# Twelve of sixteen pair token tiles as three products of float32r halves

**Trace summary.** How to read it: one execution, slowest core, us unless ns; L and a number is a source line. 1 busy time by engine, 2 the same in 40 slices (tenths; PEclk the granted TensorE clock), 3 DMA queues, 4 the chain that set the end, 5 groups by cost and what they waited for, 6 DMA issues and landing times.

```text
span 419.7 us, 9980 instructions
## 1 busy us (share of the span) xinstructions
PE 407.2 (97%) x3721; PEld 341.7 (81%) x3721; DVE 325.4 (78%) x884; ACT 259.4 (62%) x504; POOL 179.9 (43%) x261
## 2 busy tenths in 40 slices
PE   6999899999999999989999999999999999999996
PEld 5989899999999999864777766678766876886786
DVE  0477699889798978746799988999999888773652
ACT  1134545466556664579766886678988879265561
POOL 2256434355666465660065535455335442630100
PEclk9899999999999999999999999999999999999999
DMA  7898898777978964314785763224555463203102
GB/s 214 265 234 236 224 220 217 184 176 189 215 182 205 193 178 105 64 39 116 197 227 133 244 198 105 91 67 77 77 92 148 139 133 77 72 6 75 48 21 73
DMA packets 83986, 60.38 MB, mean 144 GB/s; under 512 B 67491, under 2 KB 73484, under 8 KB 83939
## 3 DMA queue, kind: packets, MB, share of 16 engines
q1 hardware_dynamic: 83939, 59.76, 57.5%
HBM read 35.57 MB, written 7.94 MB: 104 GB/s over the span
## 4 chain that ended last, share of the span: by engine, by line
PE 76%; DVE 8%; POOL 5%; ACT 4%; issue 3%; DMA 2%; SPq 1%; DVEq 0%; ACTq 0%; POOLq 0%
PE bank L592 12%; PE bank L820 8%; PE bank L822 8%; PE bank L821 8%; PE bank L796 5%; PE bank L800 5%; PE bank L797 5%; PE bank L799 5%; PE bank L798 5%; PE bank L893 2%; PE bank L650 2%; PE bank L653 2%; DVE x L1334 2%; DMA xa_sb<-in_xa 1%; POOL v L1162 1%
## 5 line engine op out<-in xcount | busy, mean ns | idle before, releaser
L1488 DVE SCALAR_TENSOR_TENSOR glo<-g,up,ghi 128x512 f16<-128x512 f32 (+2 forms) x108 | 81.8, 777 | 31.8 <-ACT ghi L1026 31.6
L820 PE MATMUL bank<-w2hi,ghi 128*128 128x192 f16 (+2 forms) x414 | 101.9, 246 | 0.4 <-ACT ghi L1026 0.4
L821 PE MATMUL bank<-w2lo,ghi 128*128 128x192 f16 (+2 forms) x414 | 101.8, 246 | 0.0
L822 PE MATMUL bank<-w2hi,glo 128*128 128x192 f16 (+2 forms) x414 | 101.8, 246 | 0.0
L1017 ACT ACTIVATE g<-bank,b_sb,down 128x512 f32<-128x512 f32 (+2 forms) x108 | 81.3, 763 | 32.2 <-PE bank L800 28.4
L1026 ACT ACTIVATE ghi<-g,up 128x512 f16<-128x512 f32 (+2 forms) x108 | 76.1, 709 | 0.0
L592 PE MATMUL bank<-wtok_sb,xa_sb 128*128 128x192 f32 x384 | 69.8, 332 | 1.9 <-DMA xa_sb<-in_xa 1.9
L592 PEld LDWEIGHTS bank<-wtok_sb,xa_sb 128*128 128x128 f32 x384 | 62.2, 191 | 2.2 <-DMA xa_sb<-in_xa 2.1
L1162 POOL TENSOR_TENSOR v<-x,v 128x384 f16<-128x384 f32 x32 | 27.6, 863 | 65.8 <-ACT v L962 65.8
L962 ACT CAST v<-x 128x384 f16<-128x384 f32 x32 | 16.4, 513 | 60.1 <-DVE x L1334 60.1
L1177 POOL TENSOR_TENSOR v<-x,v 128x512 f16<-128x512 f32 (+2 forms) x18 | 21.9, 1216 | 53.6 <-ACT v L989 53.3
(11 more groups left out here) (215 smaller groups left out, 945.9 us busy)
## 6 DMA issues: line engine op xcount, KB each, us to landing
xa_sb<-in_xa SPq DMA_DIRECT2D x32, 384.0 KB, 3.7
xb_sb<-in_xb SPq DMA_DIRECT2D x16, 384.0 KB, 4.5
out_ab<-h SPq DMA_DIRECT2D x15, 384.0 KB
wmax<-in_ain SPq DMA_DIRECT2D x5, 768.0 KB, 6.9
aout_sb<-in_aout SPq DMA_DIRECT2D x5, 576.0 KB, 5.5
raw<-in_ain SPq DMA_DIRECT2D x3, 768.0 KB, 5.2
wst<-in_ain SPq DMA_DIRECT2D x2, 768.0 KB, 5.5
h<-in_txtb SPq DMA_DIRECT2D x16, 90.0 KB, 4.0
```

The costliest lines, as they stand in the source:

```text
L820: eng.matmul(out, hi, w2hi[:, q, :], start=(q == 0), stop=False)
L821: eng.matmul(out, hi, w2lo[:, q, :], start=False, stop=False)
L822: mm = eng.matmul(out, lo, w2hi[:, q, :], start=False, stop=(q == KH - 1))
L1488: eng.scalar_tensor_tensor(glo[:, s % 2, q, 0:N], g32[:, u % 4, 0:N], up[:, 3:4], ghi[:, s % 2, q, 0:N], ALU.mult, ALU.subtract).then_inc( ...
```

**Starting point.**

- time before, median of 3: 421.98 us (420.14 to 422.52)
- the profiled execution's own time: 421.48 us
- its span: 419.7 us
- TensorE matmul, share of the span: 97%
- TensorE weight load: 81%
- VectorE: 78%
- ScalarE: 62%
- GpSimd: 43%
- granted TensorE clock: 0.996

**Reference program.**

```python
h = einsum('bnp,ep->bne', patches, W) + b          # 32 x 196 tokens, 768 -> 192
h = concatenate([h, txt], axis=1)                  # 32 x 273 rows
h = h + attn(layernorm(h))                         # causal, softmax(x x^T / sqrt(192)) x
h = h + ffn(layernorm(h))                          # gelu MLP 192 -> 768 -> 192, routed for 6 class rows
```

**Patch.** For pair tiles 4 to 15 the fp32 product of patches and weights becomes three products of float32r values: high patches by high weights, high patches by low weights, low patches by high weights. The high part is a ScalarE copy into a float32r buffer, the low part a GpSimd subtraction. Weights are split once (slots -2 to 0), patches half a tile per slot, one or two slots ahead of their product. The load of a later pair tile now waits for the split of the tile whose buffer it takes, not for its product. Two functions that stood twice in the kernel now stand once.

```diff
...
 PEAK_SLOT = 8
 WARM_UP = 36
+SPLIT_PAIR = 4
 N_STEP = NB * 2 // 4
...
         xl_sb = sb("xl_sb", [128, KP, 128], F32, actx)
         wtok_sb = sb("wtok_sb", [128, KP, D], F32, actx)
+        wth = sb("wth", [128, KP, D], F32R, actx)
+        wtl = sb("wtl", [128, KP, D], F32R, actx)
+        xbh = sb("xbh", [128, 3, KP // 2, 128], F32R, actx)
+        xbl = sb("xbl", [128, 3, KP // 2, 128], F32R, actx)
         w1st = sb("w1st", [128, 2, HID], F32, actx)
         w2st = sb("w2st", [128, KH, D], F32, actx)
...
         ld_xa = [sem(f"ld_xa{b}") for b in range(4)]
         ld_xb = [sem(f"ld_xb{b}") for b in range(2)]
+        wt_high = sem("wt_high")
+        wt_low = sem("wt_low")
+        xbh_ready = sem("xbh_ready")
+        xbl_ready = sem("xbl_ready")
+        tokb_half = sem("tokb_half")
         left_done = sem("left_done")
         left_ready = sem("left_ready")
...
                 if valid(p + 2, NP):
-                    eng.wait_ge(tokb_done, p + 1)
+                    if p < SPLIT_PAIR:
+                        eng.wait_ge(tokb_done, p + 1)
+                    else:
+                        eng.wait_ge(xbl_ready, 2 * (p - SPLIT_PAIR) + 2)
                     eng.dma_start(xb_sb[:, p % 2], xb[p + 2]).then_inc(ld_xb[p % 2], 16)
                 if i in mid_slot:
...
                 if not valid(n, NP):
                     return
+                if n >= SPLIT_PAIR:
+                    pair_half(n, first // (KP // 2))
+                    return
                 if first == 0:
                     eng.wait_ge(ld_xb[b], (n // 2 + 1) * 16)
...
                 if last == KP:
                     mm.then_inc(tokb_done, 1)
+
+            def pair_half(n, half):
+
+                m, out = 2 * n + half, ps_b[n % 2][:, 0:D]
+                if m == 2 * SPLIT_PAIR:
+                    eng.wait_ge(wt_low, 2)
+                if half == 0 and after(n, 2):
+                    eng.wait_ge(hb_ready, 2 * n - 2)
+                eng.wait_ge(xbl_ready, m - 2 * SPLIT_PAIR + 1)
+                for j in range(KP // 2):
+                    k = KP // 2 * half + j
+                    hi, lo = xbh[:, m % 3, j, :], xbl[:, m % 3, j, :]
+                    eng.matmul(out, hi, wth[:, k, :], start=(k == 0), stop=False)
+                    eng.matmul(out, hi, wtl[:, k, :], start=False, stop=False)
+                    mm = eng.matmul(out, lo, wth[:, k, :], start=False, stop=(k == KP - 1))
+                mm.then_inc(tokb_done if half else tokb_half, 1)
             def turn_peaks():
...
                 eng.copy(vcp[:, g, HI2:VW], xc32[:, g, 128:D]).then_inc(c_hi, 1)
+            def high_wtok():
+                for k in range(3):
+                    eng.wait_ge(ld_first[k], 32)
+                eng.copy(wth[:, :, :], wtok_sb[:, :, :]).then_inc(wt_high, 1)
+
+            def high_patches(m):
+                n, half = m // 2, m % 2
+                if not 2 * SPLIT_PAIR <= m < NB:
+                    return
+                eng.wait_ge(ld_xb[n % 2], (n // 2 + 1) * 16)
+                if m - 3 >= 2 * SPLIT_PAIR:
+                    if half:
+                        eng.wait_ge(tokb_half, (m - 3) // 2 - SPLIT_PAIR + 1)
+                    else:
+                        eng.wait_ge(tokb_done, (m - 3) // 2 + 1)
+                k = KP // 2 * half
+                eng.copy(xbh[:, m % 3, :, :], xb_sb[:, n % 2, k:k + KP // 2, :]).then_inc(xbh_ready, 1)
+
             def exponents(n):
                 b = n % 2
...
                     if i < NB - 1:
                         keep_last_rows(i)
+                if i == -2:
+                    high_wtok()
+                high_patches(i + 7)
             def gelu(s, q):
...
                 eng.tensor_tensor(lo[:, part, :], w[:, part, :], hi[:, part, :], ALU.subtract).then_inc(w_low, 1)
+            def low_wtok(first, last):
+                eng.wait_ge(wt_high, 1)
+                eng.tensor_tensor(wtl[:, first:last, :], wtok_sb[:, first:last, :], wth[:, first:last, :],
+                                  ALU.subtract).then_inc(wt_low, 1)
+
+            def low_patches(m):
+                n, half = m // 2, m % 2
+                if not 2 * SPLIT_PAIR <= m < NB:
+                    return
+                eng.wait_ge(xbh_ready, m - 2 * SPLIT_PAIR + 1)
+                k = KP // 2 * half
+                eng.tensor_tensor(xbl[:, m % 3, :, :], xb_sb[:, n % 2, k:k + KP // 2, :], xbh[:, m % 3, :, :],
+                                  ALU.subtract).then_inc(xbl_ready, 1)
+
             mid_slot = {1: own_masks, 3: split_c, 10: lambda: scale_rows(0), 12: lambda: low_weights(0),
                         14: lambda: low_rows(0), 15: lambda: scale_rows(1), 16: lambda: low_weights(1),
...
                 if i == 0:
                     scale_c(1)
+                low_patches(i + 6)
                 if i in mid_slot:
                     mid_slot[i]()
                 scales(i + 4)
+                if i == -1:
+                    low_wtok(0, KP // 2)
+                if i == 0:
+                    low_wtok(KP // 2, KP)
             def step(c):
```

More of the change, by code:

```diff
@@ L10 @@
 F16 = mybir.dt.float16
+F32R = mybir.dt.float32r
 U32 = mybir.dt.uint32
@@ L851, in spread_class_peaks @@
                 eng.matmul(ps_ct[:, 128:131], ones[:, :], diag[:, :], start=True, stop=True).then_inc(cw_peaks, 1)
[L853 to L860, removed]
             def class_inner(a):
```

**Effect.** The edit cost 3.8% of the run time.

The kernel after takes 436.94 us (median; 435.81 to 437.54), beside 421.26 us for the kernel before in the same runs: a ratio of 1.038, 95% interval 1.035 to 1.041. The change makes the kernel slower by about 16 us. The profiled execution after has a span of 435.8 us, 16.1 us more than the one before; its own time was 437.54 us.

What follows compares the result with a forecast made beforehand. The prediction took TensorE to bound the kernel where the change acts, with VectorE and GpSimd close behind. It summed 422 + 1.1 (float32r products) + 1 (delay from GpSimd's subtraction) = 424 us, range 415 to 436.

Steps and rivals of the forecast that it cites:

- The pace of float32r: TensorE's half-tile products: weight loads set the pace, 0.116 us each; a half takes 1.04 us, 1.1 us more over 24 halves.
- The two sides: TensorE's float32r products: faster alternative 417 us, slow far end about 435 us; chances given: faster 0.34, slower 0.44.
- float32r at the pace of f16 products (417 us): TensorE's products load and stream at f16 pace: 24 halves give back 0.25 us each, 6 us; faster 0.34.
- the fp32 pace of 0.166 us per instruction (435 us): TensorE's moving columns stream at fp32 pace: nine take 1.49 us, 12 us more in all; slower overall 0.44.
- most of that is absorbed, and I allow 1 us: GpSimd's subtraction ahead of the reciprocal roots delays VectorE in slots with weight or row splits; cost allowed 1 us.
- The prediction's opening step: Slot loop: TensorE bounds the kernel, its waits running over patch products, 2.98 us for 18 fp32 instructions; VectorE and GpSimd close.

Runs made afterwards that it cites:

- the unused split behind the roots: Kernel after with subtractions moved behind the reciprocal roots and plain fp32 products; TensorE neither uses nor awaits the splits: 432.77 us, ratio interval 1.025 to 1.031.

**Why the prediction was wrong.**

The prediction gave 424 us, range 415 to 436; the kernel took 436.94 us. The main cause of the slowdown is GpSimd's subtraction of the low patches, 1.0 us in each of 24 slots: with 21 of the 24 left out, and all else of the change in place, the kernel took 424.93 us, and with the splits in place but plain fp32 products it took 437.44 us.

- **The pace of float32r.** The step: weight loads, not columns, would set the pace, at an estimated 0.116 us per instruction by the loader's time on fp32 columns, so that nine instructions cost 0.05 us more per half tile than the six before (24 x 0.05 is 1.2 us, where the sum has 1.1). The trace shows 0.112 us, 9 x 0.112 = 1.01 us for 0.99 us, and one float32r load lasts 191 ns as an fp32 load does. The pace held; that the load sets it, and not the columns, fits these numbers, but no run separates the two. Over images 9 to 31 casts and products together added less than 0.2 us.
- **The two sides.** The prediction's other outcomes were float32r at the pace of f16 products (417 us) and at the fp32 pace of 0.166 us per instruction (435 us). Neither pace occurred. That the measured time lies near the second is chance: its 12 us came from another engine.
- **The step that failed: "most of that is absorbed, and I allow 1 us".** This is the subtraction on GpSimd. The prediction had its path right, ahead of the reciprocal roots, so that VectorE gets them later, but gave no reason for the 1 us, and this term was mis-sized: 21 subtractions cost about 12 us. Each takes GpSimd 1.0 us, and 0.57 us of each came through.
- **Why so little was absorbed.** GpSimd is busy for less than half of the span, and waited 65.8 us in all for ScalarE ahead of its low rows before the change, which looks like room. But these 32 waits belong to a ring: GpSimd's low rows, its splits and reciprocal roots, VectorE's normalising, ScalarE's cast, and GpSimd's low rows again. The shortest of them, 1.39 us, is the time that VectorE and ScalarE need for their part; by this estimate 32 x 1.39 = 44.5 us of the waits were no room, and 21.3 us were, 0.7 us per image. The prediction's opening step, that TensorE bounds the kernel where the change acts, missed this too: from 86 to 120 us the chain of waits ran over GpSimd, VectorE and ScalarE alone before the change already. The mean slot from image 16 to 31 was 5.35 us, and with 0.95 us more in the ring, ahead of the roots, it took 6.13 us. Slots with a weight split beside the subtraction took 5.9 to 6.5 us.
- **Why moving it does not help.** Behind the roots the gap of 1.4 us or more, in which GpSimd waits for VectorE and ScalarE, looks free, yet with the subtraction moved there the kernel took 436.88 us. Then TensorE waited 10.0 us for low patches; and with plain fp32 products, so that nothing on TensorE waits for them, the kernel still took 432.77 us. There the subtraction runs while VectorE has the low parts of the exponents or the normalised rows to do, and holds them up: the low parts took 0.795 us on average, not 0.63. With a fill of nearly the same length (0.94 us, the subtraction 1.02) that reads nothing in its place, they took 0.626 us and the kernel 425.13 us. So GpSimd's gap is not free for work that reads SBUF, because VectorE is doing in it what can't go on beside such work.
- **What stays open.** The effect in the kernel after itself is the sum of later roots and longer VectorE instructions (8.8 us more waiting and 6.7 us more running time in three VectorE groups); how far each alone moves the end was measured only for the subtraction behind the roots. A fill ahead of the roots was not tried, so the share of the two in the 12 us is not shown.

The Trainium skill, page "SBUF — State Buffer", section "SBUF: two separate sides", says that VectorE and GpSimd share one pair of ports as an exclusive lock, which a VectorE instruction takes in a two-port mode, or, with two SBUF inputs, only against a GpSimd instruction that reads SBUF. The traces fit it: with two SBUF inputs an instruction took 1.23 us beside the subtraction and 0.62 us beside the fill; two instructions on fp32 rows with one input, which the fill also held up, took 1.19 us and not 0.66, as the rule has it for a two-port mode, though no row names the mode; adds with one of their inputs in PSUM took 0.413 us in either. With that rule the prediction could have counted the subtraction as time taken from VectorE too, which was busy 78% of the span.

**What to carry to other kernels.**

Idle time of an engine is room only if no ring of waits runs through it, so before work is put on a half-idle engine, follow one period of the chain round: if it returns to that engine once per period, only what is left of its wait beyond the other engines' part of the ring is room, and added work past that lengthens the period (here by 0.78 us for 1.0 us of work). Work that reads SBUF on GpSimd can also take time from VectorE's instructions between SBUF tiles, so count it as VectorE time as well: with nothing on TensorE waiting for them, 24 subtractions cost 7.6 us more than fills of nearly the same length. And three float32r products of 192 columns cost as much on TensorE as one fp32 product (0.34 and 0.33 us), so that such a split had nothing to win here even with its preparation for free.

**What the hardware showed that was not expected.**

- A VectorE instruction with two SBUF inputs that meets a running GpSimd subtraction is not slowed but put off: with the unused split behind the roots, the ten low parts of the exponents that began beside a subtraction from 62 to 178 us ended 0.48 to 0.49 us after its end, whenever they began, and took 0.69 to 1.25 us by the record instead of 0.62.
- float32r loads its weights like fp32 (191 ns a load of 128 columns; f16 99 ns), and with 192 moving columns one product follows another by 0.112 us, against 0.166 us for each of the two instructions of an fp32 product. The Trainium skill, page "TensorE: Matmul & The Clock Gate", section "Weight-path perf modes — Fast Weight Load (FWL) and DoubleRow", says that the fast weight load is on when there are 128 weights and the input dtype is not FP32. fp32's 191 ns and f16's 99 ns agree; float32r, which that sentence taken by the name would let load fast, took 191 ns, so by the measurement it stands with fp32.
- TensorE's idle time can have a second price. In the kernel after it stood idle for 2.05 us until 146.89 us, behind the low parts of the exponents, and some 0.4 us later its granted clock fell to half (windows of 2 us, the clock is the third number from the end):

```profile
144.00:146.00 2.00, 0.84 (x8) 0.67 (x7) 1.52 (x6) 0.37 (x2) 1.27 (x3) 1.00 0.89 243
146.00:148.00 2.00, 1.11 (x10) 1.10 (x11) 1.97 (x8) 0.63 (x2) 0.04 (x1) 0.82 0.14 52
148.00:150.00 2.00, 2.00 (x18) 1.97 (x16) 1.86 (x6) 0.33 (x3) 2.00 (x4) 0.50 0.02 4
150.00:152.00 2.00, 2.00 (x22) 2.00 (x20) 1.96 (x5) 1.58 (x6) 1.92 (x3) 0.83 1.03 198
```

At 0.50, that is 1.2 of 2.4 GHz, an f16 product takes 0.16 us and not 0.08 us, for about 3.4 us. Not each such pause does this: after a longer one, 2.29 us until 121.32 us, the clock stayed at 1.00. It is not a main cause: with the subtraction behind the roots the mean clock of the span was 0.996, as before, and the time the same 437 us.
